# The key and output sides of the inverse are formed before the values: a delta-rule layer with a gated channel mix, reordered

### What does this kernel compute?

```python
xn = layernorm(x)
h  = layernorm(xn) * gamma + beta
k, q, v = h @ Wk.T + bk, h @ Wq.T + bq, h @ Wv.T + bv     # 64, 64, 512 wide
# row by row, W (512 x 64) starts at zero
y_t = W @ q_t
W   = W - 0.01 * outer(W @ k_t - v_t, k_t)
s   = xn + y
x_prev = xn moved down by one row
r  = sigmoid((mu_r * xn + (1 - mu_r) * x_prev) @ W_r.T)
kk = (mu_k * xn + (1 - mu_k) * x_prev) @ W_k.T
out = x + s * silu(r * (square(relu(kk)) @ W_v.T))
```

### Which lines change?

The pieces `tk` and `u_and_qs` go. In their place `outputs_and_keys` multiplies the transposed inverse of a chunk, scaled by -LR, by the masked query products and the keys side by side (192 columns), and `through_keys` carries the result through the keys to what acts on the old state (256 columns). `s_and_y` then forms output and new state from the values and the old state with no `u` between them. On the high and low parts ScalarE and VectorE get `bg_high`, `bg_low`, `qg_high`, `qg_low` for `kp_high`, `kp_low`, `u_high`, `u_low`. The level's last sum (`double_blocks(p, LEVELS)`) moves behind `kq_by_rows(t)`, `inverse_transposed(p)` in between the two `kq_transposes(t)`, and on VectorE `kq_rows(t)` stands ahead of `inverse_done(p)`. The second `xn_transposes`, `s_and_y`, and the couple and double pieces change their places in the step. The last tile has an order of its own on all engines, with its recurrence among its own channel products, and leaves out new states that nobody reads. The diff, cut to its core:

```diff
             def t_high(p):
                 act.wait_ge(t_done, p.nth(1, 1))
                 if not (isinstance(p.pair, int) and p.off < 1):
-                    act.wait_ge(u_mm, p.nth(J, 0))
-                copy(tT[0][:, 0], ypick[:, 0])
+                    act.wait_ge(bg_mm, p.nth(1, 0))
+                copy(inv[0][:, 1], ypick[:, 1], scale=-LR)
                 act.wait_ge(yT_mm, p.nth(1, 1))
-                copy(tT[0][:, 1], b_ps[:, 0:C]).then_inc(t_hi, 1)
...
+            def bg_high(p):
+                act.wait_ge(bg_mm, p.nth(1, 1))
+                made = y_ps[:, 0:J * 3 * DS].rearrange("p (j q) -> p j q", j=J)
+                own = bg[0]
+                copy(own[:, :, 0:C], made[:, :, 0:C])
+                for k in range(2):
+                    last = copy(own[:, :, C + k * DS:C + (k + 1) * DS], made[:, :, C:C + DS])
+                last.then_inc(bg_hi, 1)
+            def qg_high(p):
+                act.wait_ge(qg_mm, p.nth(1, 1))
+                copy(qg, b_ps.rearrange("p (k j q) -> p k j q", k=2, j=J)).then_inc(qg_hi, 1)
...
                 if main:
                     kq_copy(t)
-                if prev:
-                    t_high(p)
-                if main:
                     kqT_copy(t, 0)
                     kqT_copy(t, 1)
+                if prev:
+                    t_high(p)
+                if main:
                     v_high(t, 0)
                 if prev:
-                    kp_high(p)
-                    u_high(p, 0)
+                    bg_high(p)
                 if main:
                     at_high(t)
                     v_high(t, 1)
+                if prev:
+                    qg_high(p)
+                if main:
                     turned_blocks(t, 1)
                 if nxt:
                     transposed(n, 0)
+                if main:
+                    turned_blocks(t, 2)
+                    relu(t, 0)
                 if prev:
                     s_high(p, 0)
                 if main:
-                    relu(t, 0)
-                    turned_blocks(t, 2)
                     squared(t, 0)
+                    turned_blocks(t, 3)
                 if nxt:
...
             def t_low(p):
                 dve.wait_ge(t_hi, p.nth(1, 1))
-                rest(tT[1][:, 0], ypick[:, 0], tT[0][:, 0])
-                rest(tT[1][:, 1], b_ps[:, 0:C], tT[0][:, 1]).then_inc(t_lo, 1)
-            def kp_low(p):
-                dve.wait_ge(kp_hi, p.nth(1, 1))
+                for j, whole in ((1, ypick[:, 1]), (0, a_ps[:, 3 * C:4 * C])):
+                    last = V.scalar_tensor_tensor(inv[1][:, j], whole, -LR, inv[0][:, j].bitcast(F32),
+                                                  ALU.mult, ALU.subtract)
+                last.then_inc(t_lo, 1)
+            def bg_low(p):
+                dve.wait_ge(bg_hi, p.nth(1, 1))
+                made = y_ps[:, 0:J * 3 * DS].rearrange("p (j q) -> p j q", j=J)
+                hi, lo = bg
+                rest(lo[:, :, 0:C], made[:, :, 0:C], hi[:, :, 0:C])
+                pairs = [m[:, :, C:2 * C].rearrange("p j (k e) -> p j k e", k=2) for m in (lo, hi)]
+                rest(pairs[0], made[:, :, C:C + DS].unsqueeze(2).to_broadcast([P, J, 2, DS]), pairs[1]).then_inc(bg_lo, 1)
+            def qg_low(p):
+                dve.wait_ge(qg_hi, p.nth(1, 1))
                 low = slice(DS, 2 * DS)
-                V.scalar_tensor_tensor(kp[low], b_ps[low, 0:J * C].rearrange("p (j q) -> p j q", j=J), -LR,
-                                       kp[low].bitcast(F32), ALU.mult, ALU.subtract).then_inc(kp_lo, 1)
...
+                rest(qg[low], b_ps[low].rearrange("p (k j q) -> p k j q", k=2, j=J), qg[low]).then_inc(qg_lo, 1)
...
                 if nxt and not begun:
                     stats(n)
+                if main and not begun:
+                    kq_rows(t)
                 if prev:
                     inverse_done(p)
                 if main and not begun:
-                    kq_rows(t)
-                if prev:
+                    v_rows(t, 0)
+                if nxt:
+                    carry_over(n)
+                if prev:
+                    xn_rebuilt(p, 0)
                     t_low(p)
-                if main and not begun:
-                    v_rows(t, 0)
-                if nxt:
-                    carry_over(n)
-                if prev:
-                    xn_rebuilt(p, 0)
                 if nxt and not begun:
                     normalise(n)
                 if prev:
-                    kp_low(p)
+                    bg_low(p)
                 if main and not begun:
                     masked(t)
                     v_rows(t, 1)
...
                     pick_factors(t, 2)
-                if prev:
-                    u_low(p, 0)
                 if main:
                     gate_low(t, 0)
                     gate_low(t, 1)
+                if prev:
+                    qg_low(p)
                 if begun:
...
             def inverse_transposed(p):
                 pe.wait_ge(t_done, p.nth(1, 1))
+                nc.tensor.transpose(a_ps[:, 3 * C:4 * C], ypick[:, 0], ident).then_inc(yT_mm, 1)
+            def outputs_and_keys(p):
+                pe.wait_ge(t_lo, p.nth(1, 1))
+                pe.wait_ge(at_lo, p.nth(1, 1))
                 if not (isinstance(p.pair, int) and p.off < 1):
-                    pe.wait_ge(kp_lo, p.nth(1, 0))
-                nc.tensor.transpose(b_ps[:, 0:C], ypick[:, 1], ident).then_inc(yT_mm, 1)
...
+                    pe.wait_ge(y_add, p.nth(J, 0))
+                rows = blocks(p.par)
+                for j in range(J):
+                    last = split_mm(y_ps[:, j * 3 * DS:(j + 1) * 3 * DS], cut(inv, ALL, j),
+                                    (rows[:, j, ATK_HI], rows[:, j, ATK_LO]), True, True)
+                last.then_inc(bg_mm, 1)
+            def through_keys(p):
+                pe.wait_ge(bg_lo, p.nth(1, 1))
+                if isinstance(p.pair, int) and p.off < 1:
+                    pe.wait_ge(fold_done, 1)
                 if p.off < NT - 1:
                     pe.wait_ge(kqT_ev, (p + 1).nth(J, 1))
+                def add(out_, lhsT, rhs, start=False):
+                    return nc.tensor.matmul(out_, lhsT, rhs, start=start, stop=False, skip_group_check=True)
+                add(b_ps[:, 0:J * C].rearrange("p (j q) -> p j q", j=J), fold, kqT[:, :, KQT_Q[p.par]], start=True)
+                places = b_ps.rearrange("p (k j q) -> p k j q", k=2, j=J)
+                rows = ak[p.par]
                 for j in range(J):
-                    rows = kn[p.par][:, j]
-                    last = split_mm(b_ps[:, j * C:(j + 1) * C], (rows[:, 0:2 * DS], rows[:, 2 * DS:4 * DS]),
-                                    cut(tT, ALL, j), True, True)
-                last.then_inc(kp_mm, 1)
-            def u_and_qs(p, j):
+                    hi, lo = rows[:, j, 7 * DS:9 * DS], rows[:, j, 5 * DS:7 * DS]
+                    whole, part = (m[:, j].rearrange("p (k q) -> p k q", k=2) for m in bg)
+                    add(places[:, :, j], lo, whole)
+                    add(places[:, :, j], hi, whole)
+                    last = add(places[:, :, j], hi, part)
+                last.then_inc(qg_mm, 1)
+            def s_and_y(p, j):
                 if j == 0:
-                    pe.wait_ge(kp_lo, p.nth(1, 1))
+                    pe.wait_ge(qg_lo, p.nth(1, 1))
                     pe.wait_ge(v_lo, p.nth(J, 2))
                 if j or not (isinstance(p.pair, int) and p.off < 1):
+                    pe.wait_ge(sc_lo, states(p, j))
+                if j:
                     pe.wait_ge(y_add, p.nth(J, j))
-                    pe.wait_ge(sc_lo, p.nth(J, j))
-                split_mm(u_ps, cut(tT, ALL, j), cut(v[p.par], ALL, j), True, False)
-                mm(u_ps, kp[:, j], s_hi[p.par], False, False)
-                mm(u_ps, kp[:, j], s_lo[p.par], False, True).then_inc(u_mm, 1)
...
+                mm(y_ps, qg[:, 0, j], s_hi[p.par], True, False)
+                mm(y_ps, qg[:, 0, j], s_lo[p.par], False, False)
+                if j == 0 or more(p):
+                    next_state(p, j)
+                own_values(y_ps, p, j, False, True).then_inc(y_mm, 1)
+            def next_state(p, j):
+                def add(lhsT, rhs):
+                    return nc.tensor.matmul(s_ps[p.par], lhsT, rhs, start=False, stop=False, skip_group_check=True)
+                hi, lo = cut(v[p.par], ALL, j)
+                add(qg[:, 1, j], s_hi[p.par])
+                add(qg[:, 1, j], s_lo[p.par])
+                add(bg[1][:, j, C:2 * C], hi)
+                add(bg[0][:, j, C:2 * C], hi)
+                add(bg[0][:, j, C:2 * C], lo).then_inc(s_mm, 1)
+            def own_values(out_, p, j, start, stop):
+                return split_mm(out_, (bg[0][:, j, 0:C], bg[1][:, j, 0:C]), cut(v[p.par], ALL, j), start, stop)
+            def closing_output(p):
+                own_values(a_ps, p, 1, True, False)
+                pe.wait_ge(sc_lo, states(p, 1))
```

(273 more changed lines are left out.)

70 lines of the change are left out of this document (30 added, 40 removed).

### What did one profiled run look like?

How to read it: one execution, slowest core, us unless ns; L and a number is a source line. 1 busy time by engine, 2 the same in 40 slices (tenths; PEclk the granted TensorE clock), 3 DMA queues, 4 the chain that set the end, 5 groups by cost and what they waited for, 6 DMA issues and landing times.

```text
span 1213.2 us, 21445 instructions
## 1 busy us (share of the span) xinstructions
PE 1185.6 (98%) x6994; PEld 1034.8 (85%) x6994; DVE 932.7 (77%) x1859; ACT 686.2 (57%) x1436; POOL 584.5 (48%) x629
## 2 busy tenths in 40 slices
PE   6899999999999999999999999999999999999995
PEld 5788888888888888888888888888888888888884
DVE  8777887777887777887777887777877777877752
ACT  7655555655556655556655556655556655556541
POOL 3654544553545453545454545554445544445531
PEclk9999999999999999999999999999999999999997
DMA  5111110111110111110111110111110111111000
GB/s 193 36 52 45 52 45 31 38 43 52 44 51 20 50 43 52 43 52 17 52 43 52 43 52 17 52 43 52 43 52 17 52 43 52 43 52 35 23 21 27
DMA packets 29796, 55.39 MB, mean 46 GB/s; under 512 B 2384, under 2 KB 3024, under 8 KB 29776
## 3 DMA queue, kind: packets, MB, share of 16 engines
q1 hardware_dynamic: 28800, 54.53, 12.5%
q10 hardware_dynamic: 976, 0.60, 0.2%
HBM read 38.35 MB, written 16.78 MB: 45 GB/s over the span
## 4 chain that ended last, share of the span: by engine, by line
PE 97%; DVE 2%; ACT 0%; issue 0%; POOL 0%; POOLq 0%; DVEq 0%
PE f_ps L1113 62%; PE u_ps L1113 13%; PE a_ps L1113 5%; PE s_ps L1326 4%; PE x_ps L1287 3%; PE f_ps L1147 2%; PE a_ps L1282 2%; PE b_ps L1113 2%; PE b_ps L1254 1%; PE a_ps L1254 1%; PE b_ps L1294 1%; PE f_ps L1167 1%; PE x_ps L1270 1%; DVE act L852 0%; DVE bn L812 0%
## 5 line engine op out<-in xcount | busy, mean ns | idle before, releaser
L941 DVE TENSOR_TENSOR ypick<-x_ps,pick 128x256 f32<-128x256 f32 x192 | 80.4, 419 | 159.4 <-PE x_ps L1287 159.4
L402 POOL TENSOR_TENSOR v_lo<-v,v_hi 128x512 fp32r<-128x512 f32 x64 | 96.5, 1508 | 218.5 <-ACT v_hi L495 218.5
L852 DVE SCALAR_TENSOR_TENSOR mix<-xt,rest_mu,mix 128x256 f32<-128x256 f32 x128 | 169.8, 1367 | 1.3 <-ACT mix L495 1.3
L416 POOL TENSOR_TENSOR actT_lo<-act,actT_hi 128x512 fp32r<-128x512 f32 x64 | 92.0, 1439 | 149.5 <-ACT actT_hi L625 149.5
L1113 PE MATMUL f_ps<-xkT_hi,wfk_lo 128*128 128x256 f32 x512 | 151.3, 295 | 0.0
L1113 PE MATMUL f_ps<-xkT_lo,wfk_hi 128*128 128x256 f32 x512 | 144.4, 282 | 0.0
L1113 PE MATMUL f_ps<-xkT_hi,wfk_hi 128*128 128x256 f32 x512 | 144.4, 282 | 0.0
L422 POOL TENSOR_TENSOR o<-o,g 128x512 f32<-128x512 f32 x64 | 88.0, 1375 | 81.7 <-DVE o L987 81.7
L495 ACT ACTIVATE turn<-a_ps 128x256 f32<-128x256 f32 x192 | 73.0, 380 | 90.3 <-PE a_ps L1282 90.3
L1113 PE MATMUL f_ps<-wr_hi,xrT_lo 128*128 128x512 f32 x256 | 111.7, 436 | 0.0
L495 ACT ACTIVATE u_hi<-u_ps 128x512 fp32r<-128x512 f32 x64 | 38.3, 599 | 127.8 <-PE u_ps L1113 127.8
(11 more groups left out here) (189 smaller groups left out, 3528.5 us busy)
## 6 DMA issues: line engine op xcount, KB each, us to landing
x_in<-x SPq DMA_DIRECT2D x32, 512.0 KB, 3.4
x_res<-x SPq DMA_DIRECT2D x32, 512.0 KB, 4.4
out<-o SPq DMA_DIRECT2D x64, 256.0 KB, 2.0
stage<-Wv_t SPq DMA_DIRECT2D x2, 512.0 KB, 6.8
g<-Wfk_t SPq DMA_DIRECT2D x2, 512.0 KB, 10.7
x_res<-Wfv_t SPq DMA_DIRECT2D x2, 512.0 KB, 14.0
gate_r<-Wr_t SPq DMA_DIRECT2D x1, 512.0 KB, 12.0
o<-Wr_t SPq DMA_DIRECT2D x1, 512.0 KB, 12.7
```

The lines of the kernel that those rows point to most:

```text
L402: nc.gpsimd.tensor_tensor(v[t.par][1][:, j], v32, v[t.par][0][:, j].bitcast(F32), ALU.subtract).then_inc(v_lo, 1)
L416: nc.gpsimd.tensor_tensor(actT[1][:, half], act32[:, half], actT[0][:, half].bitcast(F32), ALU.subtract).then_inc(act_lo, 1)
L852: last = V.scalar_tensor_tensor(own[:, c], xt[:, c, 0:TT], rest_mu[:, mu, c:c + 1], own[:, c], ALU.mult, ALU.add)
L941: V.tensor_tensor(ypick, x_ps[:, 0:C].unsqueeze(1).to_broadcast([P, 2, C]), pick[:, i - 1], ALU.mult).then_inc(picked, 1)
```

### How long did it take before?

| | before |
|---|---|
| median of 3 runs | 1216.38 us (1214.83 to 1218.26) |
| the profiled execution's own time | 1215.19 us |
| its span | 1213.2 us |
| TensorE matmul busy | 1185.6 us, 98% |
| VectorE busy | 932.7 us, 77% |
| ScalarE busy | 686.2 us, 57% |
| GpSimd busy | 584.5 us, 48% |
| TensorE's share of the chain of waits | 97% |
| mean granted TensorE clock | 0.993 of full speed |

### Did it help?

Change in run time: +4.3%.

The changed kernel takes 1268.4 us (median of 4 runs, 1268.36 to 1271.21) where the kernel before takes 1216.06 us (4 runs, one more than in the table before): 52 us more, a ratio of 1.0432 (95% interval 1.0418 to 1.0446). The forecast was 1243 us with a range of 1206 to 1270; the direction came and so did the main wait, and the size was short by half (27 us forecast).

What follows compares the result with a forecast made beforehand. The prediction took TensorE to bound the kernel. Waits of 2.1 us less 0.5 of work gave +1.6 us over 30 steps, at most 48, counted as 40; less 13 of tail, about 27 up: 1243 us, range 1206 to 1270.

Steps and rivals of the forecast that it cites:

- Bound: Whole kernel: TensorE, busy 98% of the span, sets the step of about 38 us by what it issues plus waits for.
- Work: TensorE's products in each step: those dropped and added come to about -0.5 us a step, 16 us less in all.
- Tail: End of the span after the last channel product, 24.7 us before: the last tile's chain runs earlier, 13 us less.
- The wait at `first_blocks`: TensorE waits 1.1 us a step, as bg_low precedes the mask that feeds first_blocks; 0.3 us added for t_low.
- The later turns: Turned blocks of the inverse: 0.35 us for the first, behind qg_high, 0.4 for later ones, per step.
- The discount: Sum over 30 steps: at most 48 us of loss counted as 40, since a wait in one place loosens the next.
- The way to the other side: VectorE and ScalarE slack hides the waits, only work and tail count: about 1187 us; chance of faster 0.2.

### Why was the prediction right in kind and short by half?

The main cause of the 52 us is the order in the steps: ScalarE and VectorE work that the new form needs (`t_high`, `t_low`, `bg_high`, `bg_low`: the high and low parts of the inverse and of its products) stands between TensorE's products and the mask that starts the next tile's inverse, and TensorE has too little to do meanwhile. In the changed kernel the weight loads of `first_blocks` wait about 1.2 us for `z` in each of 32 tiles, 38.7 us in all. With the inverse's last sum and transposition back in their old places, `outputs_and_keys` one `v_half` earlier and `bg_high` ahead of `v_high`, the kernel took 1230.6 us instead of 1268.4, with the same arithmetic in every step; 11 of those 38 us came with the inverse's pieces alone and 27 with the other two moves, which were not tried apart.

- **Bound.** The forecast said that a step costs what TensorE issues plus what it waits for. That held. The step went from 36.6 to 38.8 us.
- **Work, 16 us less.** Forecast -0.5 us a step, for six products of 512 columns and six of 128 that go and six of 192 and seven of 256 that come. Where the new pieces run without a wait, in the kernel with `outputs_and_keys` early, the six products of 192 columns take 0.65 us and the seven of 256 take 0.85 (forecast 0.67 and 0.83): -1.39 - 0.62 + 0.65 + 0.85 is -0.51 us. Right for these pieces.
- **Tail, 13 us less.** From the start of the last tile's key product to the end took 60.5 us before and 47.4 after, 13.1 less. Right. With the last tile alone put back into the old manner the kernel took 1283.7 us and this stretch 62.1, so the gain is that of the last tile's own order.
- **The wait at `first_blocks`.** Forecast 1.1 us, since `bg_low` stands ahead of the mask and so of `z`, with 0.3 for `t_low` besides. (It set 2.1 us for `products` and one `k_half` in between; its rows give 0.52 + 1.43, 1.95, and so a wait of 1.2.) In the traced step TensorE would have issued all ahead of `z` by 650.96 us, by stream times from the start of `outputs_and_keys` at 648.36 (0.65 + 0.52 + 1.43), and `z` let it go on at 652.23: 1.27 us, with the restart of the products of `outputs_and_keys` within it. These had themselves begun 0.08 us after the matmul before them had ended, held by `t_low`. Mechanism right.
- **The later turns: the term that was mis-sized.** Forecast 0.35 us for the first turned block behind `qg_high` and 0.4 for later ones, measured 1.3: the first double piece came 0.18 us late, the `k_half` behind it, which waits for the `xt` copy on ScalarE, took 1.70 us where a streaming one takes 1.43, and a couple and a double piece further on came 0.02 us late or less. Yet each of these cost 0.27 us more, and so did the matmuls behind `z`: after a wait a pair takes 0.49 us that takes 0.22 in a stream. The forecast counted waits and no restarts. Together 0.08 for `t_low`, 1.27 + 0.27 for `z`, 0.18 + 0.27, 0.27, 0.29 and 0.28 make 2.9 us a step against 2.1 forecast. Less the 0.5 of work that is 2.4, and the step grew by 2.2; half of what is left over is a short wait that the kernel before had (its transposition of the inverse took 0.21 us, and 0.11 in the changed kernel), the rest is not followed. The forecast gave the later second `xn` transposition as the reason for the later turns, which was not tried; with the fourth turn put ahead of `squared` on ScalarE that late turn went, and the kernel took 1224.0 us instead of 1230.6.
- **The discount, the step that failed outright.** The forecast took 48 us of loss down to 40, since a wait in one place would loosen the next. The waits did not do that: they added up over 31 steps. Up to the start of the last tile's key product 31 steps are 69.2 us longer (2.23 each); less 13.1 of the tail that is 56, the difference between the spans of the two profiled executions (1269.3 and 1213.2; the medians differ by 52). Against the forecast's 27 that is 29 more: 20 from the size of a step (2.23 us against 1.6), 8 from the discount, the rest from one step more than it counted. What does trade is a wait that is removed, against the next: with the mask ahead of `bg_low` the kernel gained 11 us where 22 were expected, and with 1.43 us of products put ahead of `first_blocks` 9 where 26 were expected. In both the traces show the waits for `ypick` grow, where the factors of the next level stand behind 3.1 us of other VectorE passes.
- **The way to the other side,** that slack on VectorE and ScalarE hides the waits, failed on the order and not on the load: the span has become longer, VectorE is busy for 949 us of it (933 before) and ScalarE for 678 (686 before), 75% and 53%. Their slack is there, but not between TensorE's products and `z`.

The moved last sum and transposition of the inverse cost a fifth of the loss: undoing them alone gave 1257.6 us, 11 of the 52. The kernel with those moves undone, `outputs_and_keys` early and the fourth turn first is at 1224.0 us and still 0.57% slower than the kernel before, though it has less work and the shorter tail. Its trace still has the waits at `z`, at the first double piece and the `k_half` behind it, and at a couple piece; that these make up all of the rest was not tried.

### What carries over to other kernels?

When a change trades matmuls for a form that needs more passes on other engines, count the passes between the product and the next thing that TensorE needs, in the order of each engine's queue, against what TensorE has to issue meanwhile; here half a microsecond of saved work bought more than two of waits in every step. Price each place where TensorE runs dry at the wait plus its restart, even where the wait itself is 0.01 us. And start such a chain sooner rather than fill the time behind it: filling gained 9 us here, starting it one product group earlier gained 27.

### What did the runs show of the hardware?

A pass can double in length from a neighbour alone. `normalise` is two VectorE passes of 0.54 us. The kernel before does both in 0.99 us; in the changed kernel it comes when GpSimd begins `v_low`, and takes 1.97 us. VectorE of the kernel before, then VectorE and GpSimd of the changed kernel (start us, us, operation):

```profile
647.54 0.99 DVE L827 TENSOR_SCALAR xn<-x_in,mv,st 128x512 f32<-128x512 f32 x2
```

```profile
648.22 1.97 DVE L892 TENSOR_SCALAR xn<-x_in,mv,st 128x512 f32<-128x512 f32 x2
```

```profile
648.38 1.53 POOL L419 TENSOR_TENSOR v_lo<-v,v_hi 128x512 fp32r<-128x512 f32 x1 [3.08 <-ACT v_hi L528]
```

The longest of the 64 passes is 1.52 us against 0.55 before, and the pair ends 0.3 us behind GpSimd's own end at 649.91. The Trainium skill, "SBUF — State Buffer", "Who interferes with whom", says that a `tensor_scalar` in a two-port mode and a GpSimd instruction exclude one another for a whole instruction; the trace agrees. In the changed kernel this costs next to nothing: `bg_low`, the next pass, also needs `bg_high`, which ended at 650.03, and it began at 650.11. With the inverse's last sum and transposition back in their old places VectorE's busy time fell from 949 to 919 us, and the wait for `z` only from 38.7 to 37.7. With the mask alone moved ahead of `bg_low` it did cost: there `normalise` began at 642.57 us and took 1.97 us, and the mask, whose products had ended by 644.13, began at 644.46.

TensorE's order kept every wait where it stood: while `first_blocks` waited for `z`, products of the next `k_half` whose operands were there did not pass it. The Trainium skill, "TensorE: Matmul & The Clock Gate", "Architectural detail: the array is 16× 32×32, not 1× 128×128", says that TensorE's queue can pull weight loads ahead of matmuls in flight and that VectorE and ScalarE queues are first in, first out. That matmuls keep their order agrees with the trace; here even the weight loads stood for 38.7 us at `z`.
